# Language-model tower on eight cores: two low parts of a weight moved from GpSimd to VectorE, the first projection's matmuls reordered, gathers and row masks issued later

**Profile.** One profiled execution on the slowest core, in us unless ns is written; L12 is line 12 of the kernel. 1 busy time (PEld: TensorE's weight loads), 2 busy tenths in 40 slices (PEclk: granted clock), 3 DMA queues, 4 the chain that ended last, 5 costly groups with the idle time before them and its releaser, 6 DMA issues.

```text
span 154.0 us, 2217 instructions; the slowest of 8 cores (151.5 to 154.0 us)
## 1 busy us (share of the span) xinstructions
PE 136.7 (89%) x788; PEld 118.9 (77%) x788; DVE 116.7 (76%) x202; ACT 84.1 (55%) x162; POOL 90.9 (59%) x104
## 2 busy tenths in 40 slices
PE   0095996979899999999999989999999999999990
PEld 0083995857688789878789778987999989999770
DVE  0155339999799998999999945799999444997950
ACT  3254368659699765559881448653423297005530
POOL 5752798898899880838993623629626266040260
PEclk9999999999999999999999999999999999999999
DMA  4765136600310011000000000000300000030016
GB/s 47 237 135 187 47 103 196 111 6 7 95 36 2 0 37 35 0 0 0 0 4 0 0 0 0 0 4 0 136 0 0 4 0 2 4 136 0 2 44 228
DMA packets 5035, 7.12 MB, mean 46 GB/s; under 512 B 800, under 2 KB 3744, under 8 KB 5024
## 3 DMA queue, kind: packets, MB, share of 16 engines
q1 hardware_dynamic: 4112, 4.86, 10.3%
q0 software_dynamic: 768, 2.11, 6.0%
q10 hardware_dynamic: 144, 0.01, 0.1%
HBM read 4.88 MB, written 2.10 MB: 45 GB/s over the span
## 4 chain that ended last, share of the span: by engine, by line
PE 59%; DVE 24%; DMA 5%; ACT 3%; issue 3%; POOL 3%; DVEq 0%; ACTq 0%
DVE u L853 10%; DMA rows<-table,ids 4%; PE psT L1301 2%; PE psT L1300 2%; PE psT L1304 2%; PE psU L1207 2%; PE psU L1214 2%; PE psU L1208 2%; POOL rows L325 2%; PE psO L1320 2%; PE psO L1321 2%; PE psO L1322 2%; PE psO L1416 2%; PE psT L1230 2%; PE psZ L1229 2%
## 5 line engine op out<-in xcount | busy, mean ns | idle before, releaser
L853 DVE SCALAR_TENSOR_TENSOR u<-psU,smalls,u 128x511 f32<-128x511 f32 (+2 forms) x36 | 25.8, 744 | 3.3 <-ACT u L568 2.8
L373 POOL TENSOR_TENSOR u_lo<-u,u_hi 128x512 fp32r<-128x512 f32 x16 | 21.7, 1366 | 7.6 <-ACT u_hi L575 7.0
L379 POOL TENSOR_TENSOR g_lo<-g,g_hi 128x512 fp32r<-128x512 f32 x12 | 15.8, 1336 | 12.4 <-ACT g_hi L586 12.4
L325 POOL DMA_INDIRECT rows<-table,ids x16 | 17.4, 1087 | 5.1 <-issue 3.2
L575 ACT ACTIVATE u_hi<-u 128x512 fp32r<-128x512 f32 x16 | 10.0, 632 | 12.5 <-DVE u L853 12.2
L568 ACT ACTIVATE u<-psU,smalls 128x512 f32<-128x512 f32 x12 | 9.3, 780 | 7.7 <-PE psU L1214 6.4
L1104 PE MATMUL psZ<-ident 128*128 128x128 f32 x20 | 4.8, 428 | 7.6 <-DMA rows<-table,ids 7.6
L1229 PE MATMUL psZ<-u_hi,dt_hi 128*128 128x512 f32 x24 | 9.8, 407 | 1.2 <-ACT u_hi L575 1.2
L1104 PEld LDWEIGHTS psZ<-ident 128*128 128x128 f32 x20 | 4.5, 331 | 7.6 <-issue 7.6
L522 ACT ACTIVATE rows<-rows 128x256 f32<-128x256 f32 x16 | 7.8, 505 | 3.9 <-DMA rows<-table,ids 3.9
L1229 PE MATMUL psT<-u_hi,dt_hi 128*128 128x512 f32 x24 | 9.7, 403 | 0.0
(11 more groups left out here) (206 smaller groups left out, 451.0 us busy)
## 6 DMA issues: line engine op xcount, KB each, us to landing
dt_stage<-dt_wT SPq DMA_DIRECT2D x4, 256.0 KB, 3.2
out<-h SPq DMA_DIRECT2D x2, 512.0 KB, 2.9
g<-in_wT SPq DMA_DIRECT2D x2, 384.0 KB, 5.2
ow_stage<-out_wT SPq DMA_DIRECT2D x1, 512.0 KB, 4.4
out<-h SPq DMA_DIRECT2D x2, 256.0 KB, 2.3
rows<-table,ids POOLq DMA_INDIRECT x16, 3.2
h<-ffn_w SPq DMA_DIRECT2D x1, 256.0 KB, 4.7
out<-dt_stage SPq DMA_DIRECT2D x1, 256.0 KB, 2.5
```

Of the source, the lines that this page charges most:

```text
L325: pool.indirect_dma_start(out=rows[:, s, c, :], out_offset=None, in_=table, in_offset=at).then_inc(done, 16)
L373: pool.tensor_tensor(u_lo[:, m, :], u[:, m, :], f32(u_hi[:, m, :]), ALU.subtract).then_inc(u_lo_ready[m], 1)
L379: pool.tensor_tensor(g_lo[:, m, :], g[:, m, :], f32(g_hi[:, m, :]), ALU.subtract).then_inc(g_lo_ready[m], 1)
L853: dve.scalar_tensor_tensor(u[:, m, back:T], u_psum_tile(s, m)[:, 0:T - back], conv_w[:, m, TAPS - 1 - back:TAPS - back], u[:, m, back:T], ...
```

**Old kernel.**

| | before |
|---|---|
| time, median of 3 runs | 154.54 us (154.47 to 155.48) |
| profiled execution, its own time | 155.78 us |
| its span, slowest core (core 1) | 154.0 us |
| spans of the eight cores | 151.5 to 154.0 us |
| TensorE matmul busy | 136.7 us (89%) |
| VectorE busy | 116.7 us (76%) |
| GpSimd busy | 90.9 us (59%) |
| ScalarE busy | 84.1 us (55%) |
| chain that ended last, by engine | PE 59%, DVE 24%, DMA 5%, ACT 3%, issue 3%, POOL 3% |

**Task.**

```python
h = table[x] * keep_mask[x]                         # 32 sequences x 512 tokens, 256 wide
n = layernorm(h)                                    # eps 1e-5
u, res = split(n @ in_proj_w.T, [512, 256])
u = causal_depthwise_conv(u, conv_w, taps=4) + conv_b
delta = softplus(u @ dt_proj_w.T + dt_proj_b)
g = u * sigmoid(delta)
state = 0.9 * state + 0.1 * g_t                     # scan over the tokens
h = h + state_all @ out_proj_w.T + res
x = layernorm(h)
# x and ffn_w are rounded in blocks of 32 to a 6-bit grid times a block scale
h = h + quant(x) @ quant(ffn_w).T + ffn_b
```

**Patch.** It has five parts. The low parts of the first two row blocks of the dt weight are computed by VectorE, behind its two splits of the first normalised rows, and no longer by GpSimd; the other two stay on GpSimd, one place earlier than before against the low parts of `u`. VectorE's low part of the second half of the input weight goes behind the normalisation of chunk 2, and its third convolution of the first sequence goes ahead of the statistics of the second sequence's first chunks. TensorE's first projection is cut in three functions: all four tiles' high-by-high products of the first half come first, and the low-weight products of tiles 2 and 3 follow inside the loop. GpSimd issues all four gathers of the third sequence behind the first sequence's last `split_u`, and all four of the fourth behind the second sequence's. ScalarE masks the first two chunks of the third sequence behind `tanh(0, 3)` instead of ahead of `tanh(0, 0)`, those of the fourth sequence behind `tanh(1, 2)`, and its last two behind `tanh(1, 3)`.

```diff
@@ -147,7 +147,7 @@
         zeroed, ident_ready, const_ready, gate_b_ready = (
             sem(n) for n in ("zeroed", "ident_ready", "const_ready", "gate_b_ready"))
         in_hi_ready, in_lo_ready = sems("in_hi_ready", KD), sems("in_lo_ready", KD)
-        dt_hi_ready, dt_lo_ready = sem("dt_hi_ready"), sem("dt_lo_ready")
+        dt_hi_ready, dt_lo_by_dve, dt_lo_by_pool = (sem(n) for n in ("dt_hi_ready", "dt_lo_by_dve", "dt_lo_by_pool"))
         ow_hi_ready, ow_lo_ready = sem("ow_hi_ready"), sem("ow_lo_ready")
 
         ffn_step, ffn_turned, ffn_hi_ready, ffn_copied, ffn_lo_ready = (
@@ -333,9 +333,10 @@
                 pool.tensor_tensor(nmr1[:, cs], nm1[:, cs], rstd1[:, cs], ALU.mult).then_inc(first_nmr, 1)
 
             def dt_proj_lo(k):
+
                 pool.wait_ge(dt_hi_ready, k + 1)
                 pool.tensor_tensor(dt_lo[:, k, :], dt_stage[:, k, :], f32(dt_hi[:, k, :]),
-                                   ALU.subtract).then_inc(dt_lo_ready, 1)
+                                   ALU.subtract).then_inc(dt_lo_by_pool, 1)
 
             def linear_lo():
                 pool.wait_ge(ffn_hi_ready, 1)
@@ -427,21 +428,16 @@
             first_inverse_root(1)
             pool.wait_ge(first_n1, 2)
             gather(1, range(0, C))
-            dt_proj_lo(0)
-            dt_proj_lo(1)
-            gather(2, range(0, 1))
 
             split_u(0, 0)
-            gather(2, range(1, 2))
+            dt_proj_lo(2)
             split_u(0, 1)
-            dt_proj_lo(2)
+            split_u(0, 2)
             moments1()
             inverse_root1(1)
-            split_u(0, 2)
             dt_proj_lo(3)
             split_u(0, 3)
-            gather(2, range(2, C))
-            gather(3, range(0, 2))
+            gather(2, range(0, C))
             split_g(0, 0)
             split_g(0, 1)
             split_g(0, 2)
@@ -454,7 +450,7 @@
             inverse_root1(2)
             split_u(1, 2)
             split_u(1, 3)
-            gather(3, range(2, C))
+            gather(3, range(0, C))
             inverse_root2(0)
             split_g(1, 0)
             split_g(1, 1)
@@ -655,7 +651,6 @@
             split_u(0, 3)
             out_proj_hi()
             split_nT(1)
-            mask_rows(2, range(0, 2))
             tanh(0, 0)
             tanh(0, 1)
             split_g(0, 0)
@@ -663,6 +658,7 @@
             tanh(0, 2)
             split_g(0, 1)
             tanh(0, 3)
+            mask_rows(2, range(0, 2))
             split_g(0, 2)
             first_tap(1, 1)
             mask_rows(2, range(2, C))
@@ -678,13 +674,13 @@
             normalise1(2)
             tanh(1, 0)
             tanh(1, 1)
-            mask_rows(3, range(0, 2))
             split_g(1, 0)
             split_g(1, 1)
             split_nT(2)
             tanh(1, 2)
+            mask_rows(3, range(0, 2))
+            tanh(1, 3)
             mask_rows(3, range(2, C))
-            tanh(1, 3)
 
             first_tap(2, 0)
             split_g(1, 2)
@@ -755,6 +751,11 @@
                 dve.tensor_tensor(in_lo[:, k, :], in_stage[:, k, :], f32(in_hi[:, k, :]),
                                   ALU.subtract).then_inc(in_lo_ready[k], 1)
 
+            def dt_proj_lo(k):
+                dve.wait_ge(dt_hi_ready, k + 1)
+                dve.tensor_tensor(dt_lo[:, k, :], dt_stage[:, k, :], f32(dt_hi[:, k, :]),
+                                  ALU.subtract).then_inc(dt_lo_by_dve, 1)
+
             def out_proj_lo():
                 dve.wait_ge(ow_hi_ready, 1)
                 dve.scalar_tensor_tensor(ow_lo[:], ow_stage[:], OUT_SCALE, f32(ow_hi[:]), ALU.mult,
@@ -978,15 +979,17 @@
                     dve.tensor_scalar(gate_b[:], dt_b, 0.5, -0.5 * math.log(2.0), ALU.mult,
                                       ALU.add).then_inc(gate_b_ready, 1)
                     normalise_first(0, 1)
+            normalise_first(2, 2)
             in_proj_lo(1)
-            normalise_first(2, 2)
             first_split_nT(0)
             first_split_nT(1)
+            dt_proj_lo(0)
+            dt_proj_lo(1)
 
             convolve(0, 0, 0, 0)
             convolve(0, 1, 1, 1)
+            convolve(0, 2, 2, 2)
             statistics1(1, half_span(0), None)
-            convolve(0, 2, 2, 2)
             statistics1(1, half_span(1), bn1_done)
             dve.wait_ge(n1_ready, 1)
             variance1(span(None), bn1_done, aggr1_done, None, 1)
@@ -1167,13 +1170,16 @@
 
             def first_in_proj_hi(part, m):
                 t, o = first_tokens(part), slice(m * P, (m + 1) * P)
-                tile = u_psum_tile(0, m)
                 pe.wait_ge(first_nT_hi, part + 1)
                 for k in range(KD):
-                    pe.matmul(tile[:, t], in_hi[:, k, o], nT_hi[:, 0, k, t], start=(part == 0 and k == 0), stop=False)
+                    pe.matmul(u_psum_tile(0, m)[:, t], in_hi[:, k, o], nT_hi[:, 0, k, t], start=(part == 0 and k == 0),
+                              stop=False)
+
+            def first_in_proj_lo_weight(part, m):
+                t, o = first_tokens(part), slice(m * P, (m + 1) * P)
                 for k in range(KD):
                     pe.wait_ge(in_lo_ready[k], 1)
-                    pe.matmul(tile[:, t], in_lo[:, k, o], nT_hi[:, 0, k, t], start=False, stop=False)
+                    pe.matmul(u_psum_tile(0, m)[:, t], in_lo[:, k, o], nT_hi[:, 0, k, t], start=False, stop=False)
 
             def first_in_proj_lo(part, m):
                 t, o = first_tokens(part), slice(m * P, (m + 1) * P)
@@ -1222,8 +1228,10 @@
 
             def dt_hi_products(s, m, k):
                 o = slice(m * P, (m + 1) * P)
-                if s == 0:
-                    pe.wait_ge(dt_lo_ready, k + 1)
+                if s == 0 and k < 2:
+                    pe.wait_ge(dt_lo_by_dve, k + 1)
+                elif s == 0:
+                    pe.wait_ge(dt_lo_by_pool, k - 1)
                 if m == 0:
                     pe.wait_ge(u_hi_ready[k], s + 1)
                 pe.matmul(z_psum_tile(m), dt_hi[:, k, o], u_hi[:, k, :], start=(k == 0), stop=False)
@@ -1426,14 +1434,17 @@
             keep_clock(psZ[:, 0, 0:P], WARM_UP)
             first_to_channels(0)
             keep_clock(psZ[:, 0, 0:P], 2)
-            first_in_proj_hi(0, 0)
-            first_in_proj_hi(0, 1)
+            for m in range(M):
+                first_in_proj_hi(0, m)
             first_to_channels(1)
-            first_in_proj_hi(0, 2)
-            first_in_proj_hi(0, 3)
+            first_in_proj_lo_weight(0, 0)
+            first_in_proj_lo_weight(0, 1)
             for m in range(M):
                 first_in_proj_lo(0, m)
                 first_in_proj_hi(1, m)
+                first_in_proj_lo_weight(1, m)
+                if m < 2:
+                    first_in_proj_lo_weight(0, m + 2)
                 first_in_proj_lo(1, m)
             pe.wait_ge(first_nT_lo, 2)
             dt_proj(0, range(M), (0,))
```

**Estimate beforehand.** The prediction took VectorE's queue to bound the kernel where the change acts first, up to the second projection. Minus 0.24 us (earlier tile 0) plus 0.34 us (masks) gave plus 0.1 us: 154.6 us, range 153.7 to 155.4 us.

**After the run.** Change in run time: -0.66%.

| | before | after |
|---|---|---|
| time, median of 17 runs each | 154.33 us (153.76 to 155.48) | 153.47 us (152.38 to 154.40) |
| ratio of the times | | 0.9934, 95% interval 0.9909 to 0.9959 |
| profiled execution, its own time | 155.78 us | 154.07 us |
| its span, slowest core | 154.0 us (core 1) | 152.3 us (core 2) |
| spans of the eight cores | 151.5 to 154.0 us | 149.5 to 152.3 us |

The change makes the kernel 0.66% faster (0.41 to 0.91%), about 1.0 us. I had forecast 154.6 us, a loss of 0.1 us against the 154.54 us of the first three runs; measured is less than the lower bound of my range, 153.7 us. Medians here are over all runs of a kernel, while ratios and their intervals leave out the few runs in which some cores ran slow (one of them took 165.4 us).

The account below looks back on a forecast made before the run.

Parts of the forecast that it names:

- VectorE works almost without a break from its first convolution to the second projection, so only an earlier start can gain: First convolution (22.04 us) to second projection (39.25 us): VectorE's queue bounds; the gain is how early tile 0 is finished, 0.24 us.
- the work which leaves GpSimd is off the path: On GpSimd: work leaving it counts nothing in the sum; its four gathers in a row end before its next root.
- the slowest core stands for all: First convolution to second projection: the forecast used 22.04 and 39.25 us, times of the slowest core before.
- tile 0, the first of the first sequence's projection, is ready 0.24 us sooner: TensorE's first projection: two of 24 matmuls ahead of tile 0's end fall out, so the second projection starts 0.24 us sooner.
- the waits of TensorE for GpSimd's low parts go, and are worth nothing since it waits for VectorE later: TensorE at 33 us: its wait for a low part of u goes, but the 0.70 us wait behind VectorE takes that up.
- the masks ahead of the third sequence's first tap cost 0.34 us: ScalarE ahead of that tap: two chunks' masks take 1.1 us where 0.74 us was spare, 0.34 us too many.
- the engines make up what the other moved masks cost: Masks behind tanh(0, 3) delay taps too, but VectorE has time to make it up before the merges end.
- The rival that I named: Tile 0 comes 0.43 us sooner, masks fit ScalarE's idle time, freed GpSimd adds a little: 154.0 us; no chance of its own given.
- The sum: Whole kernel: minus 0.24 us from tile 0 plus 0.34 us from the masks, plus 0.1 us in all.

**Why the prediction was wrong.**

The forecast was 154.6 us, a loss of 0.1 us, with a range from 153.7 to 155.4 us; measured was a gain of about 1.0 us (ratio 0.9934, 0.9909 to 0.9959), to 153.47 us.

**The main cause, which the forecast did not have.** VectorE's preparation of the FFN weight runs beside GpSimd's low parts, and those of its operations that meet a GpSimd tensor_tensor are held until about the end of that one. Before the change, two or three of VectorE's operations were held on each core (1.45 us instead of 0.69 us, 1.40 instead of 0.43 us, and a third one of 1.30 to 1.52 us on five cores and of 0.93 us on a sixth, instead of 0.2 to 0.4 us); after it, one is (1.53 us instead of 0.41 us), with 0.17 us on a small one. On core 3, the extra of before is 1.10 + 0.76 + 0.97 = 2.83 us, that of after 1.12 + 0.17 = 1.29 us; the difference of 1.54 us is nearly all of the 1.65 us by which the stretch from VectorE's first convolution to TensorE's projection of the second sequence became shorter there. Over the cores the median of this stretch went from 18.15 to 16.64 us, and the part of it ahead of the preparation (10.68 us) and the part behind it (1.35 us) are the same before and after.

One more GpSimd tensor_tensor, which nobody waits for, put in GpSimd's idle time of the changed kernel, made the stretch 0.75 us longer, and the kernel took 154.66 us (ratio to before 0.9996, 0.9959 to 1.0032). So GpSimd's operation slows VectorE by running beside it, though nothing waits for it.

The Trainium skill, page "SBUF — State Buffer", section "Who interferes with whom", says that VectorE and GpSimd share one port pair, and that this is an exclusive lock: a VectorE instruction with two SBUF inputs contends with a GpSimd instruction that reads SBUF, a copy, cast or tensor_scalar can in a two-port mode, a tensor_reduce never does on this chip, and the one which issues first has the pair for its whole length. The traces agree: the CAST that began 0.28 us after GpSimd's operation ended 0.29 us after it, and the reduction (0.67 us) and the convolutions, with one input in PSUM, kept their lengths. The other way round, GpSimd's low part that began 0.06 us after a TENSOR_SCALAR of VectorE took 1.52 us, where it takes 1.28 us undisturbed.

**Which part of the change did it.** Undone one at a time from the changed kernel, with the median growth of that stretch: GpSimd's low part of tile 2 behind the second sequence's moments again (in the diff, `split_u(0, 2)` against `moments1()`), with the third dt low part one place later and VectorE's statistics ahead of its third convolution, 0.56 us; two gathers of the third sequence early again, 0.45 us, of which on two cores a wait for the FFN weight's transfer is the larger part; the first two low parts of the dt weight back on GpSimd, 0.1 us. All three leave GpSimd later in its list, and so move its tensor_tensors onto VectorE's weight preparation. They need not add up, since a small shift makes or avoids a collision.

**Step: VectorE works almost without a break from its first convolution to the second projection, so only an earlier start can gain.** Right that VectorE's queue bounds that stretch, wrong to take the lengths in it as fixed. The failed step is this one, together with the sentence that the work which leaves GpSimd is off the path, which put GpSimd's part at nothing: the operations no longer held were worth 1.5 us. The timeline of before had the sign on every core: two CASTs of 128x512, one to fp8 and one back, took 1.40 us and 0.41 us.

**Step: the slowest core stands for all.** It did not. On that core, which started its convolutions 2.4 to 3.8 us later than the others, the stretch was 17.21 us before, with two held operations; on the seven others it was 17.56 to 18.31 us, and six of them had three. After the change all are at 16.63 to 16.67 us.

**Step: tile 0, the first of the first sequence's projection, is ready 0.24 us sooner, since two matmuls fall out ahead of it.** It is not. With the old order of matmuls and the old place of the input weight's low part put back, VectorE's first convolution came 4.22 us after its normalisation of chunk 2, in the changed kernel 4.32 to 4.37 us on its fastest cores: the new order costs 0.1 us. The count of matmuls was right, but TensorE can start the product with the low part of the first half's rows only when VectorE has written it, and the low part of the input weight now stands just ahead of that on VectorE (on core 3 of the changed kernel it runs from 14.26 to 15.21 us, the low part of the rows from 15.13 to 15.81 us, and the matmul that needs these starts at 15.87 us).

**Step: the waits of TensorE for GpSimd's low parts go, and are worth nothing since it waits for VectorE later.** Right: with the GpSimd operation that nobody waits for these waits stay away, and the kernel is as slow as before all the same (ratio 0.9996).

**Step: the masks ahead of the third sequence's first tap cost 0.34 us.** The loss is there, 0.32 us from the second projection on, on every core. The masks explain half: with the two put back ahead of the tanh it fell by 0.16 us, so this term was about twice too large. The other half is with TensorE ahead of the transposes of the scanned rows, 0.17 us, where I had said that the engines make up what the other moved masks cost; whether these masks cause it was not tried, so that half stays open.

**The rival that I named,** 154.0 us by an earlier tile 0 and masks that find room, had the right side, but neither of these two held. It also had the freed GpSimd add a little, which points the right way, without the mechanism and far from its 1.5 us.

**The sum** with what was measured: 1.5 us less up to the second projection, 0.1 us more ahead of it on cores at full pace, 0.32 us more behind it, together about 1.1 us less; the ratio says 1.0 us (0.6 to 1.4).

What stays open: in the traced executions some cores go through the first projection at a slower pace, with 4.7 to 6.6 us from VectorE's normalisation of chunk 2 to its first convolution instead of 4.2 to 4.4 us on the fastest. After the change these were four. On two of them the granted clock is 0.50 (1.2 GHz) from 15 to 17 us, on the two others it reads 1.00 there although TensorE starts only 12 matmuls in these 2 us too, and 19 or 20 in the 2 us from 19 us on. Cores 2 and 7 after, stretch by stretch: window, length, busy time and number of each engine's instructions, granted clock, DMA share, GB/s.

```profile
15.00:17.00 2.00, 2.00 (x10) 2.00 (x10) 1.75 (x3) 0.60 (x1) 1.54 (x2) 0.50 0.16 61
...
19.00:21.00 2.00, 2.00 (x19) 2.00 (x18) 1.70 (x3) 1.30 (x3) 1.70 (x2) 1.00 0.47 132
```

```profile
15.00:17.00 2.00, 2.00 (x12) 2.00 (x11) 1.07 (x2) 0.06 (x1) 1.73 (x2) 1.00 0.00 1
...
19.00:21.00 2.00, 2.00 (x20) 2.00 (x19) 1.67 (x4) 1.49 (x2) 1.40 (x1) 1.00 0.21 66
```

Between traces of kernels with the new order of matmuls the number of such cores varied from none to four, 13 of 48 cores in all; with the old order it was 5 of 16. So no part of the result is laid to it.

**What to carry to other kernels.**

Before taking a queue's length as given, compare operations of the same kind and shape in it: one that takes two or three times as long as its twin may be held, and the neighbour's timeline says by whom. Adding or moving work on GpSimd, even work that nobody waits for, can change VectorE's time, so put GpSimd's tensor_tensors beside VectorE work that was not held here, such as convolution taps with an input in PSUM, or reductions. Read a bounding stretch on all cores, not on the slowest alone: here the slowest showed the smallest part of what there was to win.

**What the runs showed of the hardware.**

A VectorE operation of the FFN weight's preparation that met a GpSimd tensor_tensor of 128x512 lost what was left of that operation's 1.3 to 1.5 us, less 0.12 to 0.17 us, whatever its own size: a TENSOR_SCALAR on 128x16 went from 0.20 to 1.30 us, and a SCALAR_TENSOR_TENSOR on 128x512 from 0.69 to 1.45 us. A RECIPROCAL on 128x16 in the same place kept its 0.25 us, although GpSimd's operation ran over it on core 3 before (31.19 to 32.48 us, the RECIPROCAL from 31.30 to 31.55 us), and a TENSOR_REDUCE kept its 0.67 us (28.99 to 29.66 us on core 3 of the changed kernel, GpSimd's operation from 28.75 to 30.04 us). And how many operations are held differs from core to core within one execution, with the engines' starts against each other: before the change, GpSimd's fourth dt low part began 11.53 to 12.75 us after VectorE's first convolution, and three operations were long on six cores and two on the other two; after it, it began 10.44 to 10.47 us after, and one was long on every core.
